# A two-layer graph network on one core: node units centred and scaled whole, and the output stage's counts of units and batches moved

## The chip, the cores and the metric

The kernel runs on one core of a Trainium2 chip. The metric is the device time of one execution in microseconds (us). Three runs of the kernel before took 2278.16 to 2280.99 us, with a median of 2279.05.

## What is computed

100000 nodes with 64 features, 25000 edges (`src`, `dst`, sorted by `dst`). Two residual layers follow one another, each on a normalised and rectified copy of its input:

```
edge_index = stack([src, dst])
h = max(layernorm(x), 0);  x = x + attention(h)
h = max(layernorm(x), 0);  x = x + sage(h)

attention: q = h[src] @ Wq;  k, v = h[dst] @ Wk, h[dst] @ Wv
           a = exp(clip(q . k per head, -10, 10));  norm = segment_sum(a, src)
           out = segment_sum(a / (norm[src] + 1e-8) * v, src)
sage:      h1 = relu(mean of h over edges into a node @ W1l + b1 + h @ W1r)
           out = mean of h1 over edges into a node @ W2l + b2 + h1 @ W2r
```

The layernorm is over the 64 features and has neither scale nor offset, with eps 1e-5.

## The kernel before, in words

The edges lie in 49 rounds (also called batches) of 4 tiles of 128 edges. Edge values go to and from tables in DRAM by indirect DMAs, which POOL (GpSimd) issues: a gather (`gather`, L482) reads 128 rows of a table, a scatter (`scatter`, L493) adds 128 rows to one. Scatters of one round wait until those of the round before have landed (`scattered`), since two in flight could lose a sum. Duplicate keys within a round are summed ahead of the scatter by matmuls with 0/1 tiles (`same`).

Five engines run their own programs, written out in full order, and wait for one another on semaphores. There are three stages:

1. Attention: 49 rounds of 8 gathers of `x` and 4 scatters into `att_sums`.
2. Sage's first layer: 49 rounds of 4 gathers of `att_sums` and 4 scatters into `agg_sums`. POOL gathers round i, then scatters round i - 4 (NB = 4), and scatters the last four rounds behind all gathers. Beside it DVE makes x after the first layer, node chunk by node chunk, and stores it to `x1_dram`.
3. Output: both matrices of the second layer, for the nodes and for a copy of them at the edges.

In the output stage the nodes are 98 units of 1024 (UNITS). For each, SP loads 8 rows of 64 per partition of `x1_dram` into `xa` (a ring of 12) and of `agg_sums` into `cat`. DVE takes mean and squares of each row (`node_statistics`), ACT makes `rstd` of them (`node_rsqrt`), DVE writes (x - mean) * rstd beside the aggregate in `cat` (`node_norm`), as eight tensor_scalars of 64 columns with a scale and a `shift` per row. PE transposes, ACT copies with relu (`group`), PE multiplies by `w1`, ACT applies bias and relu (`hidden`), PE multiplies by `w2r`, and DVE adds the result to x (`output`). A unit is two such groups of 4 tiles; a batch of edges is one more, behind the unit that `EDGE_AT` names, and gives messages: DVE divides them by the count and splits them into three bf16 parts (`message`, L845 to L848), makes the 0/1 tiles (`equal`, L837), and sums the parts (`total`, L854) that PE multiplied (`sum_messages`). POOL scatters these totals into `out` (`scatter_out`).

Rows of `out` must be there ahead of the scatters. The first DIRECT units are stored straight to `out` by SP (`store_direct`), and POOL waits for all of them before its first scatter. For all other units a broadcast of b2 was written in the attention stage. Their values are kept in SBUF (KEPT of them in memory that other stages left or that batches of edges are done with, the LAST in `xa`) and added to `out` by POOL once all messages are scattered, two units to a store of 128 rows of 4 KB (`add`, L580).

The gathers of `agg_sums` for the batches start when sage's last scatter has landed. POOL gathers AHEAD batches first, then half a batch behind each round's scatters, so that batch b is complete behind round 2 (b - AHEAD) + 1. The order of DVE in the output stage is, for each s:

```python
for s in range(ALL):
    total(e of unit s - 2);  node_statistics(s + 2);  output(s - 1)
    message(e of unit s - 1);  equal(e of unit s);  node_norm(s + 2)
```

ACT's is group(s, 0), node_rsqrt(s + 2), group(s, 1), then the group of the batch, each followed by `hidden` of the group before. PE's `node_transposes`, `times_w1` and `second_layer` run one and two groups behind each other. A total may run at most 8 rounds (RING) ahead of the scatters.

Of the kernel before, what the change touches and what calls it, by code (L numbers as in the profile page):

```python
# [6 lines left out]
N, E, D, HEADS, HID = 100000, 25000, 64, 4, 128  # L7
HD = D // HEADS
P = 128
COLS = -(-E // P)  # L10
TILES = 4
ROUNDS = COLS // TILES
# [14 lines left out]
NB = 4  # L27
LEAD = 3
EARLY = range(NB, 2 * NB + 1)
LATE = 3 * NB  # L30
RING = 2 * NB
ZW = TABLE * W // (ROUNDS * P)
ZA = TABLE * D // (ROUNDS * P)
# [14 lines left out]

R8 = 8
UNITS = 2 * (FULL + 1)  # L50
DIRECT = 24
PLACES = 14
KEPT = ROUNDS - 1 + PLACES
LAST = UNITS - DIRECT - KEPT
NX = 12
X_AHEAD = 6
AHEAD = 27

SPREAD = 67
EDGE_AT = [DIRECT - 3 + e * SPREAD // ROUNDS for e in range(ROUNDS)]  # L60
assert DIRECT % 2 == KEPT % 2 == LAST % 2 == NX % 2 == PLACES % 2 == 0 and LAST <= NX and len(set(EDGE_AT)) == ROUNDS


def pieces(j):
# [3 lines left out]
def gnn_kernel(nc, x, src, dst, Wq, Wk, Wv, W1l, b1, W1r, W2l, b2, W2r, out):  # L68
    fp32, bf16, i32 = mybir.dt.float32, mybir.dt.bfloat16, mybir.dt.int32
    ALU, ACT, AX = mybir.AluOpType, mybir.ActivationFunctionType, mybir.AxisListType  # L70
    V, A, T = nc.vector, nc.scalar, nc.tensor

    ctx = ExitStack()
    with ctx:  # L74
        def sb(name, shape, dt=fp32):
            return ctx.enter_context(nc.sbuf_tensor(name, shape, dt))
# [115 lines left out]
        lead = [t[:, 0:TILES * D] for t in sums] + [t[:, n * TILES * D:(n + 1) * TILES * D] for t in same for n in (3, 4)]  # L192
        assert pieces(TILES) == 5 * TILES * D and len(lead) == RING
        sum_row = ring(sb, "sum_row", [P, TILES], i32)

        stats = sb("stats", [P, ROWS, 6])
        mean2 = sb("mean2", [P, ROWS])
# [2 lines left out]
        ssq2 = sb("ssq2", [P, ROWS])  # L200
        logv = sb("logv", [P, ROWS])
        rstd = sb("rstd", [P, ROWS])
        shift = sb("shift", [P, R8])
        both_r = two(sb, "both_r", [P, TILES])
        half_r = two(sb, "half_r", [P, TILES])
        weight = sb("weight", [P, TILES, HEADS])
# [25 lines left out]
        xa = [area[:, n * HALF:(n + 1) * HALF].rearrange("p (r d) -> p r d", d=D) for n in range(NX)]  # L232
        cat = [area[:, (NX + 2 * n) * HALF:(NX + 2 * n + 2) * HALF].rearrange("p (r e d) -> p r e d", e=2, d=D) for n in range(NB)]
# [18 lines left out]
        v_step, a_step = sem("vector_step"), sem("scalar_step")  # L252
# [25 lines left out]
        cat_ready, y_read, msg_ready = sem("cat_ready"), sem("y_read"), sem("messages_ready")  # L278
        catT_done, catT_copied, g_done, g_ready, w2_done = sem("catT_done"), sem("catT_copied"), sem("g_done"), sem("g_ready"), sem("w2_done")
# [18 lines left out]
        def bcast(col, inner):  # L298
            return col.unsqueeze(len(col.shape)).broadcast_to([*col.shape, inner])
# [11 lines left out]
        def node_group(s, q):  # L311
            return 2 * s + len([a for a in EDGE_AT if a < s]) + q
# [17 lines left out]
        def _(sp):  # L330
# [35 lines left out]
            sp.wait_ge(s_b2all, 1)  # L366
            begun = DIRECT
            for c in range(ROUNDS):
# [43 lines left out]
            def load_x1(s):  # L412
                if s >= NX:
                    if s - NX < DIRECT:
                        sp.wait_ge(direct_out[s % NX], 16 * (s // NX))
# [44 lines left out]
        def _(pool):  # L460
# [20 lines left out]
            def gather(to, table, row, s):  # L481
                pool.indirect_dma_start(out=to, out_offset=None, in_=table,  # L482
                                        in_offset=bass.IndirectOffsetOnAxis(ap=row, axis=0)).then_inc(s, 16)
# [15 lines left out]
            def scatter_agg(i):  # L499
                scatter(SAGE + i, agg_sums, lambda j: dst_row[:, i, j:j + 1],  # L500
                        sums[(SAGE + i) % NB][:, 0:TILES * D].rearrange("p (t d) -> p t d", d=D))

            def scatter_out(i):
                scatter(OUT + i, out, lambda n: dst_row[:, i, AT[n]:AT[n] + 1],
                        lead[i % RING].rearrange("p (t d) -> p t d", d=D), round_begun)

# [15 lines left out]
            done = 1  # L522
            for i in range(EARLY.stop + 1, LATE + 1):
                for those in (range(0, 3), range(3, 6), range(6, 8)):
# [3 lines left out]
                    done += 1  # L528
            assert done == LATE + 1 - LEAD
            for i in range(LATE + 1, ROUNDS):  # L530
                pool.wait_ge(h_ready, i - NB + 1)
# [6 lines left out]

            pool.wait_ge(scattered, 64 * SAGE)
            pool.wait_ge(s_z1, 16 * ROUNDS)  # L540
            for i in range(ROUNDS):
                if i >= NB:
                    pool.wait_ge(he_ready, i - NB + 1)
                after_waits()
                for j in range(TILES):
                    gather(att_got[i % NB][:, j, :], att_sums, src_key[:, i, j:j + 1], got_att[i % NB])
                if i >= NB:
                    scatter_agg(i - NB)
            for i in range(ROUNDS - NB, ROUNDS):
                scatter_agg(i)  # L550

            def gather_agg(b, j):
                gather(cat_e[:, b, j, 0, :], agg_sums, src_key[:, b, j:j + 1], got_agg[b % 2])
# [33 lines left out]
            for f in range(LAST // 2):  # L587
# [3 lines left out]
                s = DIRECT + KEPT + 2 * f  # L591
# [7 lines left out]
        def _(dve):  # L599
            steps = 0  # L600

            def mark(ins):
                nonlocal steps
                ins.then_inc(v_step, 1)
                steps += 1
                return steps

            def link(ins):
                dve.wait_ge(v_step, mark(ins))
# [35 lines left out]
            for n in (1, 2):  # L645
                link(V.scalar_tensor_tensor(out=b2sel[:], in0=b2part[:, n, :], scalar=ident[0:3, n:n + 1], in1=b2sel[:],
                                            op0=ALU.mult, op1=ALU.add))
# [38 lines left out]
            def statistics(of, n, negative=False):  # L686
                deviations(of, n, negative)
                V.tensor_tensor(ssq[:, 0:n], ssq2[:, 0:n], diff[:, 0:n], ALU.add).then_inc(ssq_ready, 1)

            def centre(of, to, n):  # L690
                return V.scalar_tensor_tensor(out=to, in0=bcast(mean2[:, 0:n], D), scalar=-0.5, in1=of, op0=ALU.mult, op1=ALU.add)
# [89 lines left out]
            for i in range(ROUNDS):  # L781
# [26 lines left out]
                compare(b)  # L808
                target(b)

            def node_statistics(s):
                dve.wait_ge(x1_in[s % NX], 16 * (s // NX + 1))
                dve.wait_ge(rstd_ready, OUT + s)
                statistics(xa[s % NX], R8, True)

            def node_norm(s):
                dve.wait_ge(rstd_ready, OUT + s + 1)
                link(V.scalar_tensor_tensor(out=shift[:], in0=mean2[:, 0:R8], scalar=0.5, in1=rstd[:, 0:R8],
                                       op0=ALU.mult, op1=ALU.mult))
                if s >= NB:  # L820
                    dve.wait_ge(catT_done, node_group(s - NB, 1) + 1)
                for r in range(R8):
                    ins = V.tensor_scalar(cat[s % NB][:, r, 1, :], xa[s % NX][:, r, :], rstd[:, r:r + 1], shift[:, r:r + 1], ALU.mult, ALU.add)  # L823
                ins.then_inc(cat_ready, 1)

            def output(s):
                dve.wait_ge(w2_done, node_group(s, 1) + 1)
# [22 lines left out]
            def total(i):  # L850
                b = OUT + i
                dve.wait_ge(sum_done, b + 1)
                dve.wait_ge(scattered, 64 * (OUT + max(i - RING + 1, 0)))
                V.reduce_sum(lead[i % RING].rearrange("p (t d) -> p t d", d=D),  # L854
                             PARTS.rearrange("p (t k d) -> p t d k", k=3, d=D), axis=AX.X).then_inc(sums_ready, 1)
# [7 lines left out]
            for s in range(ALL):  # L863
                e = edge_behind(s - 2)
# [6 lines left out]
                e = edge_behind(s - 1)  # L871
                if e is not None:
                    message(e)
                e = edge_behind(s)
# [329 lines left out]
```

## Time and profile before

| | |
|---|---|
| runs, median (lowest to highest) | 2279.05 us (2278.16 to 2280.99) |
| the profiled execution | 2282.81 us, its span 2281.1 us |
| busy in the span | PE 1371.1, DVE 1444.0, ACT 790.7, POOL 1764.9 us |
| data moved | 322.63 MB, 141 GB/s over the span |
| attention, sage, output | to about 790, 1524 and 2281 us |

Times in rows are in us from the start of the span unless they say ns. Durations of one engine overlap a little, since an instruction's end is counted with its write. "[0.30 <-issue]" behind a row is the idle time of the engine ahead of it and what ended it. The issuing of a DMA by POOL has its busy part in the row; the 0.30 us ahead of each belong to it as well.

### The profile page before, as it was taken

The page shows a single profiled execution, that of the slowest core. Times are in us where ns is not written, and L with a number is a line of the kernel's source. Part 1 is how long each engine was busy: PE and PEld are TensorE (multiplying, and loading weights), DVE is VectorE, ACT ScalarE, POOL GpSimd, SP SyncE. Part 2 cuts the span into 40 slices and gives each one's busy share as a digit, 9 for nine tenths or more (in the row PEclk, how much of TensorE's full clock was granted, in tenths as well). Part 3 has the DMA queues.
Part 4 walks back from the last instruction along what each step waited for, and adds up shares of the span by engine and source line. Part 5 has one row for each costly group of instructions (what it writes and reads, how often), then busy time and mean ns, then how long its engine had stood idle before and what let it go on. Part 6 is the DMA issues. An engine that isn't in the chain of part 4 may idle for free. (4 is left out here: it accounts for less than half of the span.)

```text
span 2281.1 us, 29073 instructions
## 1 busy us (share of the span) xinstructions
PE 1371.1 (60%) x7723; PEld 1053.3 (46%) x7723; DVE 1444.0 (63%) x6315; ACT 790.7 (35%) x2160; POOL 1764.9 (77%) x1425
## 2 busy tenths in 40 slices
PE   2466666666667672533333333329999999997730
PEld 1344444444445442533333333326677777776520
DVE  4366555556655554865655656638899999998520
ACT  2556552222222221322222222215555555554420
POOL 7778777777777776888888888867778778787673
PEclk9878777888888875555555555559999999999875
DMA  8944344444444454856566666446665566565489
GB/s 318 347 99 110 88 102 96 102 99 102 111 101 102 99 145 114 242 161 177 156 175 160 176 162 169 109 90 182 176 146 116 120 121 117 118 120 112 72 160 187
DMA packets 307939, 322.63 MB, mean 141 GB/s; under 512 B 210786, under 2 KB 215144, under 8 KB 307778
## 3 DMA queue, kind: packets, MB, share of 16 engines
q1 hardware_dynamic: 177986, 229.54, 30.3%
q0 software_dynamic: 115088, 65.25, 23.9%
q10 hardware_dynamic: 14704, 26.00, 3.6%
q8 instruction: 63, 1.03, 0.2%
q14 instruction: 98, 0.80, 0.1%
HBM read 175.74 MB, written 144.91 MB: 141 GB/s over the span
## 5 line engine op out<-in xcount | busy, mean ns | idle before, releaser
L1021 PE MATMUL bank<-parts,same 128*128 128x64 f32 x980 | 220.5, 422 | 395.8 <-DVE same L657 395.8
L482 POOL DMA_INDIRECT places<-in_x,places x352 | 342.4, 973 | 108.6 <-issue 98.4
L1021 PEld LDWEIGHTS bank<-parts,same 128*128 128x128 f32 x980 | 212.7, 331 | 403.6 <-ACT parts L977 403.6
L493 POOL DMA_INDIRECT agg_sums<-sums,dst_row x196 | 315.6, 1610 | 68.5 <-issue 58.9
L493 POOL DMA_INDIRECT att_sums<-sums,sum_row x196 | 309.9, 1581 | 69.1 <-issue 58.2
L1118 PE MATMUL bank<-catT,w 128*128 128x512 f32 x490 | 263.1, 619 | 10.0 <-ACT catT L996 9.2
L1131 PEld LDWEIGHTS bank<-w2r,gT 128*128 128x128 f32 x1568 | 206.0, 193 | 90.5 <-issue 76.6
L482 POOL DMA_INDIRECT big<-agg_sums,src_key x196 | 191.7, 978 | 62.0 <-issue 56.7
L482 POOL DMA_INDIRECT places<-att_sums,src_key x196 | 191.1, 975 | 61.9 <-issue 52.7
L673 DVE BATCH_NORM_STATS2 stats<-places 128x6 f32<-128x64 f32 x548 | 78.0, 211 | 248.1 <-DMA places<-in_x,places 248.1
L1063 PE MATMUL bank<-big 128*128 128x391 bf16 x392 | 150.4, 384 | 123.7 <-DVE big L745 120.3
L1131 PE MATMUL bank<-w2r,gT 128*128 128x64 f32 x1568 | 200.5, 271 | 0.0
L657 DVE SCALAR_TENSOR_TENSOR same<-key_row,keys_f,bank 128x128 f32<-128x128 f32 (+3 forms) x392 | 190.8, 541 | 13.5 <-DMA key_row<-key_dram 13.2
L996 ACT ACTIVATE catT<-bank 128x512 f32<-128x512 f32 x245 | 144.7, 591 | 151.8 <-PE bank L1100 151.7
L493 POOL DMA_INDIRECT out<-sums,dst_row x100 | 160.4, 1604 | 42.1 <-issue 38.1
L823 DVE TENSOR_SCALAR area<-area,rstd,shift 128x64 f32<-128x64 f32 x784 | 187.1, 342 | 3.6
L493 POOL DMA_INDIRECT out<-same,dst_row x96 | 153.6, 1600 | 42.8 <-issue 40.7
L1021 PE MATMUL bank<-places,same 128*128 128x68 f32 x980 | 144.2, 313 | 63.4 <-DVE places L713 63.4
L990 ACT ACTIVATE gT<-bank,b1c 128x512 f32<-128x512 f32 x245 | 167.7, 685 | 39.2 <-PE bank L1118 33.9
L1021 PEld LDWEIGHTS bank<-places,same 128*128 128x128 f32 x980 | 137.0, 225 | 72.6 <-DVE places L713 72.3
L1049 PE MATMUL bank<-big 128*128 128x392 bf16 x392 | 102.9, 441 | 103.7 <-ACT big L939 80.3
L785 DVE TENSOR_SCALAR z_inv<-places 128x16 f32<-128x16 f32 x49 | 11.6, 236 | 229.2 <-DMA places<-att_sums,src_key 229.2
(142 smaller groups left out, 2890.4 us busy)
## 6 DMA issues: line engine op xcount, KB each, us to landing
att_sums<-places SPq DMA_DIRECT2D x49, 552.5 KB
area<-att_sums SPq DMA_DIRECT2D x49, 544.0 KB, 4.6
agg_sums<-places SPq DMA_DIRECT2D x49, 520.0 KB, 3.0
key_row<-key_dram ACTq DMA_DIRECT2D x98, 256.0 KB
x_dram<-area SPq DMA_DIRECT2D x49, 512.0 KB, 2.7
area<-x_dram SPq DMA_DIRECT2D x98, 256.0 KB, 4.2
area<-agg_sums SPq DMA_DIRECT2D x98, 256.0 KB, 3.5
area<-in_x SPq DMA_DIRECT2D x48, 512.0 KB, 3.4
```

What stands on the lines that cost most here:

```text
L482: pool.indirect_dma_start(out=to, out_offset=None, in_=table, in_offset=bass.IndirectOffsetOnAxis(ap=row, axis=0)).then_inc(s, 16)
L493: pool.indirect_dma_start(out=table, out_offset=bass.IndirectOffsetOnAxis(ap=row_of(j), axis=0), in_=values[:, j, :], in_offset=None, comp ...
L657: ins = V.scalar_tensor_tensor(out=same[b % 2][:, pieces(j):pieces(j + 1)], in0=key_row[b % 2][:, 0:w], scalar=keys_f[:, b, j:j + 1], in1= ...
L673: ins = V.bn_stats(stats[:, r, :], of[:, r, :])
L823: ins = V.tensor_scalar(cat[s % NB][:, r, 1, :], xa[s % NX][:, r, :], rstd[:, r:r + 1], shift[:, r:r + 1], ALU.mult, ALU.add)
L990: A.activation(gT[g % 2][:], G[g % 2], ACT.Relu, bias=b1c[:, 0:1]).then_inc(g_ready, 1)
L996: A.activation(catT[g % 2][:], CATT[:, g % 2, :], ACT.Relu).then_inc(catT_copied, 1)
L1021: ins = T.matmul(to[:, i * width:(i + 1) * width], same[b % 2][:, pieces(j) + i * P:pieces(j) + (i + 1) * P], values[:, j, :], start=(j == ...
L1049: ins = T.matmul(HIST[:, h, 0:HI + 1], low[i % 2][:, t, h * P:(h + 1) * P], high[i % 2][:, t, :], start=(c == 0), stop=(c == COLS - 1))
L1063: T.matmul(HIST[:, c % 2, 0:HI], one, hist_hi[:, h, :], start=(h == 0), stop=False)
L1118: T.matmul(G[g % 2], w1[:], catT[g % 2][:], start=True, stop=True).then_inc(g_done, 1)
L1131: ins = T.matmul(to[:, o:o + D], gT[g % 2][:, t * P:(t + 1) * P], w2r[:], start=not direct, stop=not direct or (q == 1 and t == 3))
```

## The change

`DIRECT` goes from 24 to 26, `KEPT` from 62 to 60, so that `LAST` stays 12 and the stores at the end go from 37 to 36. `AHEAD` goes from 27 to 26. `EDGE_AT` held 21, 22, 23, 25, 26, 27, 29 and so on to 86 (67 units for 49 batches); it now holds 24 to 30 without a gap, then 31, 32, 34, 35, 37 and so on to 90. `node_norm` loses its `shift` and its eight steps: `node_statistics` writes the centred rows in one instruction of 512 columns, `node_norm` multiplies them in place by `rstd` in another. The gathers of sage's last four rounds (THIN) are issued in pairs among the scatters.

```diff
-DIRECT = 24
+DIRECT = 26
-KEPT = ROUNDS - 1 + PLACES
+KEPT = 60
-AHEAD = 27
-SPREAD = 67
-EDGE_AT = [DIRECT - 3 + e * SPREAD // ROUNDS for e in range(ROUNDS)]
+AHEAD = 26
+ALIKE, MORE = 6, 18
+EDGE_AT = [DIRECT - 2 + e + max(e - ALIKE, 0) * MORE // (ROUNDS - 1 - ALIKE) for e in range(ROUNDS)]
...
+THIN, BARE = 4, 2
...
-            for i in range(ROUNDS):
-                if i >= NB:
+            def gather_att(i, those=range(TILES)):
+                if i >= NB and 0 in those:
                     pool.wait_ge(he_ready, i - NB + 1)
                 after_waits()
-                for j in range(TILES):
+                for j in those:
                     gather(att_got[i % NB][:, j, :], att_sums, src_key[:, i, j:j + 1], got_att[i % NB])
+
+            for i in range(ROUNDS - THIN):
+                gather_att(i)
                 if i >= NB:
                     scatter_agg(i - NB)
-            for i in range(ROUNDS - NB, ROUNDS):
-                scatter_agg(i)
+            late = [(i, a) for i in range(ROUNDS - THIN, ROUNDS) for a in range(2)]
+            for r in range(THIN + NB):
+                for i, a in late[len(late) * r // (THIN + NB - BARE):len(late) * (r + 1) // (THIN + NB - BARE)]:
+                    gather_att(i, range(2 * a, 2 * a + 2))
+                scatter_agg(ROUNDS - THIN - NB + r)
...
+            def node_h(s):
+                return cat[s % NB][:, :, 1, :]
             def node_statistics(s):
                 dve.wait_ge(x1_in[s % NX], 16 * (s // NX + 1))
                 dve.wait_ge(rstd_ready, OUT + s)
-                statistics(xa[s % NX], R8, True)
+                statistics(xa[s % NX], R8)
+                if s >= NB:
+                    dve.wait_ge(catT_done, node_group(s - NB, 1) + 1)
+                centred[s] = mark(centre(xa[s % NX], node_h(s), R8))
 
             def node_norm(s):
                 dve.wait_ge(rstd_ready, OUT + s + 1)
-                link(V.scalar_tensor_tensor(out=shift[:], in0=mean2[:, 0:R8], scalar=0.5, in1=rstd[:, 0:R8],
-                                       op0=ALU.mult, op1=ALU.mult))
-                if s >= NB:
-                    dve.wait_ge(catT_done, node_group(s - NB, 1) + 1)
-                for r in range(R8):
-                    ins = V.tensor_scalar(cat[s % NB][:, r, 1, :], xa[s % NX][:, r, :], rstd[:, r:r + 1], shift[:, r:r + 1], ALU.mult, ALU.add)
-                ins.then_inc(cat_ready, 1)
+                dve.wait_ge(v_step, centred[s])
+                V.tensor_tensor(node_h(s), node_h(s), bcast(rstd[:, 0:R8], D), ALU.mult).then_inc(cat_ready, 1)
```

POOL at the end of sage, before: the last five gathers and scatters of a round each, then the other scatters and the gathers of 27 batches.

```order
L482 DMA places<-att_sums,src_key 128x68 x4
L493 DMA agg_sums<-sums,dst_row 101920x64 x4
L482 DMA places<-att_sums,src_key 128x68 x4
L493 DMA agg_sums<-sums,dst_row 101920x64 x4
L482 DMA places<-att_sums,src_key 128x68 x4
L493 DMA agg_sums<-sums,dst_row 101920x64 x20
L482 DMA big<-agg_sums,src_key 128x64 x108
```

And now, from the gathers of round 45 on:

```order
L483 DMA places<-att_sums,src_key 128x68 x2
L494 DMA agg_sums<-sums,dst_row 101920x64 x4
L483 DMA places<-att_sums,src_key 128x68 x2
L494 DMA agg_sums<-sums,dst_row 101920x64 x4
L483 DMA places<-att_sums,src_key 128x68 x4
L494 DMA agg_sums<-sums,dst_row 101920x64 x4
L483 DMA places<-att_sums,src_key 128x68 x2
L494 DMA agg_sums<-sums,dst_row 101920x64 x4
L483 DMA places<-att_sums,src_key 128x68 x2
L494 DMA agg_sums<-sums,dst_row 101920x64 x4
L483 DMA places<-att_sums,src_key 128x68 x4
L494 DMA agg_sums<-sums,dst_row 101920x64 x12
```

The twelve scatters in a row (rounds 46 to 48) were twenty (44 to 48), and the sixteen gathers ahead of them are spread over six rounds.

DVE in a direct unit, before, from the output of the unit three behind to the squares of the next:

```order
L830 TENSOR_TENSOR area<-area,bank 128x512
L818 SCALAR_TENSOR_TENSOR shift<-mean,rstd 128x8
L823 TENSOR_SCALAR area<-area,rstd,shift 128x64 x8
L673 BN_STATS stats<-area 128x6 x8
L677 SCALAR_TENSOR_TENSOR mean<-stats 128x8
```

And now:

```order
L698 SCALAR_TENSOR_TENSOR area<-mean,area 128x8x64
L841 TENSOR_TENSOR area<-area,bank 128x512
L835 TENSOR_TENSOR area<-area,rstd 128x8x64
L680 BN_STATS stats<-area 128x6 x8
L687 TENSOR_TENSOR mean<-stats 128x8
```

The centring (L698) has come in ahead of the output (L841), and one multiplication (L835) stands where `shift` and eight steps stood.

## Rows read from the trace of the kernel before

**Rows 1.** Windows, output stage: busy us (count) by engine, granted clock, DMA share, GB/s
```profile
1700.00:1800.00 100.00, 92.18 (x652) 72.46 (x651) 93.99 (x406) 51.41 (x104) 80.69 (x58) 1.00 0.60 121
```

**Rows 2.** Timeline of POOL, last gather ahead of the first scatter: start us, length us
```profile
1659.60 0.95 POOL L482 DMA_INDIRECT big<-agg_sums,src_key  x1 [0.30 <-issue]
...
1664.98 1.63 POOL L493 DMA_INDIRECT out<-sums,dst_row  x1 [4.43 <-issue]
```

**Rows 3.** Timeline of POOL: first scatters of rounds 45 and 48, first chunk store
```profile
2137.43 1.55 POOL L493 DMA_INDIRECT out<-same,dst_row  x1 [2.29 <-issue]
...
2167.93 1.55 POOL L493 DMA_INDIRECT out<-sums,dst_row  x1 [2.33 <-issue]
...
2179.00 1.55 POOL L580 DMA_INDIRECT out<-places,chunk_row  x1 [3.92 <-issue]
```

**Rows 4.** Windows, the chunk stores at the end
```profile
2200.00:2220.00 20.00, 0.00 (x0) 0.00 (x0) 0.00 (x0) 0.00 (x0) 16.69 (x11) 0.50 1.06 211
```

**Rows 5.** Timeline of DVE, ACT and POOL at the end of sage
```profile
1477.96 0.17 DVE L785 TENSOR_SCALAR z_inv<-places 128x16 f32<-128x16 f32 x1 [5.10 <-DMA places<-att_sums,src_key]
...
1490.03 0.37 ACT L902 COPY sums<-bank 128x256 f32<-128x256 f32 x1 [4.36 <-PE bank L1021]
...
1486.74 1.55 POOL L493 DMA_INDIRECT agg_sums<-sums,dst_row  x1 [2.44 <-DMA agg_sums<-sums,dst_row]
...
1515.29 1.55 POOL L493 DMA_INDIRECT agg_sums<-sums,dst_row  x1 [2.34 <-DMA agg_sums<-sums,dst_row]
```

**Rows 6.** Timeline of PE and DVE in the direct units
```profile
1534.02 0.61 PE L1100 MATMUL bank<-ident,area 128*128 128x128 f32 x4
...
1538.81 0.61 PE L1100 MATMUL bank<-ident,area 128*128 128x128 f32 x4
...
1541.93 1.13 PE L1118 MATMUL bank<-catT,w 128*128 128x512 f32 x2 [0.37 <-ACT catT L996]
...
1536.36 0.69 DVE L830 TENSOR_TENSOR area<-area,bank 128x512 f32<-128x512 f32 x1 [3.01 <-PE bank L1131]
...
1638.28 0.69 DVE L830 TENSOR_TENSOR area<-area,bank 128x512 f32<-128x512 f32 x1 [0.77 <-PE bank L1131]
...
1660.49 0.68 DVE L830 TENSOR_TENSOR area<-area,bank 128x512 f32<-128x512 f32 x1
```

**Rows 7.** Groups by line: count, busy us, mean ns, idle before and releaser
```profile
L823 DVE TENSOR_SCALAR area<-area,rstd,shift 128x64 f32<-128x64 f32 x784 | 187.1, 342 | 3.6
...
L691 DVE SCALAR_TENSOR_TENSOR gT<-mean,places 128x256 f32<-128x256 f32 x49 | 20.5, 417 | 0.0
```

**Rows 8.** Timeline pairs of POOL and DVE; tile out (min/median/max ns); groups by line
```profile
1478.77 1.82 POOL L493 DMA_INDIRECT agg_sums<-sums,dst_row  x1 [0.30 <-issue]
...
1479.06 1.22 DVE L795 TENSOR_TENSOR bank<-area,zn 128x1024 f32<-128x1024 f32 x1
...
1668.80 1.71 POOL L493 DMA_INDIRECT out<-sums,dst_row  x1 [0.30 <-issue]
...
1668.86 1.56 DVE L837 TENSOR_SCALAR same<-key_row,keys_f 128x128 bf16<-128x128 f32 x4
...
L493 POOL DMA_INDIRECT out<-sums,dst_row x100: 1552/1577/1874, 1665.0 to 2173.5; - x100
...
L493 POOL DMA_INDIRECT out<-sums,dst_row x100 | 160.4, 1604 | 42.1 <-issue 38.1
...
L482 POOL DMA_INDIRECT big<-agg_sums,src_key x196 | 191.7, 978 | 62.0 <-issue 56.7 <-DMA big<-agg_sums,src_key 3.5 <-DMA agg_sums<-sums,dst_row 1.9
...
L837 DVE TENSOR_SCALAR same<-key_row,keys_f 128x128 bf16<-128x128 f32 x196 | 67.2, 415 | 0.0
...
L847 DVE TENSOR_TENSOR parts<-parts 128x256 f32<-128x256 f32 x49 | 20.9, 426 | 1.7
```

**Rows 9.** Timeline of PE and DVE at the last batch
```profile
2129.11 1.12 PE L1100 MATMUL bank<-ident,big 128*128 128x128 f32 x4 [10.01 <-POOLq L557]
...
2141.53 0.95 DVE L854 TENSOR_REDUCE sums<-bank 128x256 f32<-128x768 f32 x1
```

More of the change, by code:

```diff
@@ L56 @@
 X_AHEAD = 6
-AHEAD = 27
-SPREAD = 67
-EDGE_AT = [DIRECT - 3 + e * SPREAD // ROUNDS for e in range(ROUNDS)]
-assert DIRECT % 2 == KEPT % 2 == LAST % 2 == NX % 2 == PLACES % 2 == 0 and LAST <= NX and len(set(EDGE_AT)) == ROUNDS
+AHEAD = 26
+ALIKE, MORE = 6, 18
+EDGE_AT = [DIRECT - 2 + e + max(e - ALIKE, 0) * MORE // (ROUNDS - 1 - ALIKE) for e in range(ROUNDS)]
+assert DIRECT % 2 == KEPT % 2 == LAST % 2 == NX % 2 == PLACES % 2 == 0 and LAST <= NX and KEPT <= ROUNDS - 1 + PLACES
 def pieces(j):
@@ L202, in gnn_kernel @@
         rstd = sb("rstd", [P, ROWS])
-        shift = sb("shift", [P, R8])
         both_r = two(sb, "both_r", [P, TILES])
@@ L809, in _ @@
                 target(b)
+            def node_h(s):
+                return cat[s % NB][:, :, 1, :]
+            centred = {}
             def node_statistics(s):
```

## The prediction, made blind

> **What bounds the kernel now.** I read first the windows by stage, then POOL's timeline at the seams of the stages, then PE and DVE there.
>
> In the output stage DVE is busy 94%, PE 92% and POOL 81% of a hundred us [rows 1], and by that view DVE is the bound. The timeline says otherwise. POOL issues the first scatter of the messages at 1664.98, that of round 45 at 2137.43 and of round 48 at 2167.93 [rows 2, 3]: 10.50 us a round up to 45. POOL's own work in such a round is four scatters of 1.60 us and two gathers of 0.98, with 0.30 of issue ahead of each [rows 8]: 10.2 us. So POOL runs at 97% of its own pace, and its 81% is only the issue time that isn't counted as busy. The totals come from DVE far ahead: the last one stands at 2141.53 [rows 9], its scatter at 2167.93. **From 1665 us on the chain is POOL alone**: 49 rounds, a wait of 3.9 us for the last to land, then 37 accumulating stores of whole chunks from 2179.00 on. At the end the DMA engines are full (share 1.06, 211 GB/s [rows 4]); a store is 128 rows of 4 KB, 0.524 MB, so 2.48 us each. 2179.0 + 37 x 2.48 = 2270.8, and with the landings behind it the span ends at 2281.1.
>
> Ahead of 1665 the chain is another. POOL's last gather of the first 27 batches is at 1659.60, and POOL then sits until 1664.98 [rows 2]: it waits for the store of direct unit 23, whose sum DVE makes at 1660.49 [rows 6]. So there PE and DVE are the bound, and before them the last scatters of sage.
>
> **The change, part by part.**
>
> *Sage's last gathers by halves.* Before, all gathers are issued by scatter 44, and the four scatters behind it each wait 2.3 to 2.4 us for the landing of the one before (2.44 and 2.34 us at the first and the last of the four, 1486.74 and 1515.29: rounds of 9.5 us [rows 5]). Now the sixteen gathers of rounds 45 to 48 are split into eight pairs, dealt 1, 1, 2, 1, 1, 2 ahead of scatters 41 to 46. A pair takes 2.6 us with its issue and fills a wait; only scatters 47 and 48 still wait. Two waits less, each 2.1 us over the usual 0.30: **-4.2 us**. Is round 48 then late? Its scatter moves to 1515.3 - 4.2 = 1511.1, and its gathers now end ahead of scatter 46, two rounds of 9.55 earlier, at 1492, and land 1.4 later. From their arrival to its sums in SBUF it takes 1477.96 to 1490.40, 12.4 us [rows 5]. So 1493.4 + 12.4 = 1505.8: 5 us to spare. DVE's and ACT's work ahead of unit 0 moves 15 us later, to 1516, and still ends before the sums of sage are loaded.
>
> *Units centred and scaled whole.* Per unit DVE drops one small step and eight tensor_scalars of 64 columns (187.1 us for 98 units, 1.9 us each [rows 7]) for a centring and a multiplication of 512 columns. Neither is in the trace: the centring of 256 columns takes 0.42, the output's sum of 512 columns, one operand in PSUM, 0.69 [rows 6, 7]. I take 0.6 to 0.7 for each: 0.7 us less a unit. The centring stands ahead of the previous unit's output, where DVE waited for PE anyway. In the direct units this pays: PE alone needs 4.79 us a unit (1534.02 to 1538.81 [rows 6]), but in every second unit ACT's copy comes late (0.37 at 1541.93 [rows 6]), since ACT waits for DVE's squares first. The mean from unit 0 to 20 is (1638.28 - 1536.36) / 20 = 5.10. With the squares 1.2 us earlier ACT is in time, and PE sets 4.79. From 1665 on the same saving lies beside POOL's rounds and is worth nothing.
>
> *26 direct units, first batch beside unit 24, 26 batches ahead.* Two more units must be stored before POOL may scatter. Output 0 moves to 1532.1; 23 x 4.79 gives output 23 at 1642.3. Output 24 comes 5.1 later. Output 25 has a batch inside: before, units 21 to 23 took 22.2 us (1638.28 to 1660.49 [rows 6]), one at 5.1, so 8.5 for each of two with a batch ahead; with 0.4 of DVE's saving left in it, 8.1: 1655.5. From DVE's sum to the scatter is 4.5 us as before (1660.49 to 1664.98): 1660.0. **-5.0 us** for the whole front, sage's 4.2 among them. The five us that POOL saves with 26 batches instead of 27 are not worth anything there: its gathers end at about 1651.4, and it waits nine us. The gathers put off go into rounds 44 and 45, which so far had a landing wait in their place: without gathers three rounds take 30.50 us (2137.43 to 2167.93 [rows 3]), 10.17 each, with them 10.50, so **+0.7** for two. SP's queue meets the two more stores where its own waits are on the same units.
>
> *One unit to each of seven batches, then 42 batches over 60 units.* PE and DVE run ahead of POOL sooner, by eight rounds at most (the ring). Nothing for the chain.
>
> *One store less at the end.* 72 units are added in 36 stores: **-2.5 us** [rows 4].
>
> *What it adds: DVE and POOL in each other's way.* In sage a scatter takes 1.82 us, not 1.55 to 1.6, while DVE multiplies 1024 columns with both operands in SBUF (1479.06, 1.22 us) [rows 8]. In the output stage scatters have a median of 1.577 and a mean of 1.604 [rows 8]; the difference, 0.027 x 196 = 5.3 us, is in the long ones, and those overlap two kinds of DVE work: the 0/1 tiles (67.2 us; the scatter at 1668.80 took 1.71 beside one) and the two subtractions of the split message (20.9 us each, both operands in SBUF; one row stands) [rows 8]. That is 5.3 of 109 us, 5%. The sum with one operand in PSUM and the 64-column steps go with no long ones. The new centring and multiplication have both operands in SBUF: some 70 units fall into POOL's rounds, 70 x 2 x 0.68 = 95 us, at 5% **+4.8 us** on the bound engine. Ends: nothing (the 64-column steps cost none), and 16% (0.25 of the 1.5 us of two multiplications in sage's row), 15 us. I take the 5%, since the nearest rows in length and stage are those of the subtractions.
> The Trainium skill, "SBUF — State Buffer", section "SBUF: two separate sides", has the pair of ports that VectorE and GpSimd share held by an exclusive lock: a VectorE instruction with two SBUF inputs and a GpSimd one that reads SBUF block each other for the whole instruction. By that rule, as an estimate with the 95 us above and POOL's 81%, the price would be 77 us; the rows show a sixteenth of it, so the size is taken from the rows.
>
> **Sum**: -5.0 + 0.7 - 2.5 + 4.8 = -2.0 us. The profiled execution took 2282.81 us (span 2281.1) and goes to 2280.8; it lies 3.8 above the median of the runs, 2279.05, which goes to **2277.0 us**. A measurement of this kernel can tell about 0.2%, 4.6 us, from no change: so the likeliest is a small gain inside it.
>
> **Rivals.**
> 1. *DVE does not disturb POOL.* Then the sum is -6.8, 2272.2 us. For it: the last gather of the first batches, beside 64-column steps, takes 0.95 us [rows 2]. Against it: the 1.82 row. Chance 0.30. If the landing waits between rounds (10.50 against 10.2) also shrink, since DVE is busy less, up to 5 more: 2267. Chance 0.10.
> 2. *The lock is dear* (slower). Place: the 140 new instructions beside POOL's rounds. Price: at the 16% of the sage row 15.2 us, 2279.05 - 6.8 + 15.2 = 2287.4. It decides from 7% of the 95 us on (no gain left), and from 12% on the kernel is slower by over 4.6. Against it: most scatters beside a subtraction are as short as any (median 1.577, mean 1.604). Chance 0.10. The Trainium skill's full lock, as an estimate 77 us, would make it 2349; the rows leave that under 0.01.
> 3. *The last batch comes late.* Batch 48 is now gathered in round 45, not 43. PE has waited for these batches already (10.01 us up to 2129.11), and the total followed its arrival by 13.4 us (2142.5) [rows 9]. Now its last gather ends 10.2 us into round 45 and lands some 1.2 later; 13.4 more make 24.8, and scatter 48 is due three rounds behind the start of 45, at 30.5: 5.7 us to spare. PE comes out of the wait at half clock (its transposes took 1.12 us, later ones 0.61 [rows 6, 9]), as before. Beyond 5.7 us every further one is on the chain; 10 us later makes +4.3, 2281. Chance 0.05, mostly still within 0.2%.
> 4. *The direct units do not speed up* (something else than the squares holds ACT). Then 24 units keep 5.10, +7.4 us: 2284. Chance 0.04.
>
> **Chances.** The forecast has 0.41, with its own range 2274 to 2280 us. Faster by over 0.2%: rival 1 with both forms, 0.40, and 0.03 of the forecast's edge: 0.43. Within: 0.41. Slower: rivals 2, 4 and a part of 3 with other mishaps of the queues, 0.16. The range reaches down to rival 1's farther form and up to rival 4: 2266 to 2284.
>
> **What would show it.** In the changed profile: the first agg gather about 4 us earlier; PE's direct units 4.8 apart; first scatter at about 1660, with nine us of POOL idle ahead; scatters of a mean of about 1.62 us, and the long ones over the new instructions; the first chunk store again at about 2179.5, and 36 of them at 2.48. Wrong if the mean scatter stays at 1.60 (rival 1) or passes 1.65 (rival 2), if POOL waits over 4 us ahead of scatter 48 (rival 3), or if the direct units stay at 5.1 (rival 4).

## The result, and the profile after

The changed kernel took 2294.26 us (median of 4 runs, 2292.58 to 2296.47), the kernel before 2278.61 us (4 runs, 2277.92 to 2280.99) on the same chip: ratio 1.0061, with a 95% interval of 1.0045 to 1.0078. **It is slower by some 15 us** (10 to 18 by the interval). The profiled execution of after has a span of 2292.7 us, 11.6 more than the one of before; that one lay 3.8 us above its median, so the two accounts agree.

The front first. Timelines of DVE (outputs 0, 23, 24 and 25) and of POOL (last early gather, first scatter), after:

```profile
1534.33 0.69 DVE L841 TENSOR_TENSOR area<-area,bank 128x512 f32<-128x512 f32 x1 [3.67 <-PE bank L1142]
...
1644.65 0.69 DVE L841 TENSOR_TENSOR area<-area,bank 128x512 f32<-128x512 f32 x1 [1.18 <-PE bank L1142]
1649.52 0.68 DVE L841 TENSOR_TENSOR area<-area,bank 128x512 f32<-128x512 f32 x1
...
1658.29 0.68 DVE L841 TENSOR_TENSOR area<-area,bank 128x512 f32<-128x512 f32 x1
...
1655.85 0.94 POOL L483 DMA_INDIRECT big<-agg_sums,src_key  x1 [0.30 <-issue]
1662.30 1.70 POOL L494 DMA_INDIRECT out<-sums,dst_row  x1 [5.51 <-DMA out<-area]
```

23 units take 110.32 us, 4.80 each, where they took 5.10 [rows 6]; over 1540 to 1640 PE is busy without a gap:

```profile
1540.00:1640.00 100.00, 100.00 (x608) 69.72 (x608) 73.84 (x336) 59.63 (x126) 76.09 (x79) 1.00 0.70 192
1700.00:1800.00 100.00, 93.50 (x665) 74.18 (x663) 86.38 (x321) 55.66 (x109) 80.15 (x55) 1.00 0.63 124
```

The second line stands beside [rows 1]: DVE fell from 94 to 86%, as the diff says, POOL's share is what it was, and yet 100 us hold 55 of its instructions in place of 58. Each became longer. The first scatter comes 2.7 us earlier than in [rows 2]. From it to the first chunk store it was 514.0 us before [rows 2, 3] and is 530.9 now: 16.9 us more. The timeline of POOL at that end, after:

```profile
2183.20 1.55 POOL L494 DMA_INDIRECT out<-sums,dst_row  x1 [2.29 <-issue]
...
2193.18 2.00 POOL L587 DMA_INDIRECT out<-places,chunk_row  x1 [2.27 <-issue]
```

Behind 2193.18 there are 99.5 us, where there were 102.1. So -2.7 + 16.9 - 2.6 = 11.6, all of the spans' difference, and the question is the 16.9. Groups by line (busy us, mean ns, idle before): the scatters from `same` before (those from `sums` stand in [rows 8]), both groups of scatters after, and the gathers behind the first scatter, before and after:

```profile
L493 POOL DMA_INDIRECT out<-same,dst_row x96 | 153.6, 1600 | 42.8 <-issue 40.7
...
L494 POOL DMA_INDIRECT out<-sums,dst_row x100 | 164.8, 1648 | 45.8 <-issue 37.6
...
L494 POOL DMA_INDIRECT out<-same,dst_row x96 | 160.2, 1669 | 37.4 <-issue 35.0
...
L482 POOL DMA_INDIRECT big<-agg_sums,src_key x88 | 88.8, 1009 | 26.8 <-issue 26.8
...
L483 POOL DMA_INDIRECT big<-agg_sums,src_key x92 | 97.8, 1063 | 28.0 <-issue 28.0
```

The tile `out` of after, its scatters alone (min/median/max ns, first and last start; `same` is the buffer from which every second round's totals come):

```profile
L494 POOL DMA_INDIRECT out<-sums,dst_row x100: 1552/1578/2051, 1662.3 to 2189.2; - x100
L494 POOL DMA_INDIRECT out<-same,dst_row x96: 1552/1583/2371, 1707.3 to 2179.3; - x96
```

The median scatter is as short as before; the mean went from 1602 to 1659 ns and the longest from 1.88 to 2.37 us [rows 8]. A few are hit hard, most not at all. The 196 scatters together are 11.0 us longer, and the 92 gathers beside them 4.9 us (their mean went from 1.009 to 1.063). That is 16 of the 16.9. The rest is the balance of four gathers more (88 before, about 5 us with their issue) and 4.0 us less of waiting for landings, all of that in the last rounds and ahead of the first store: up to round 44 the waits for landings between the rounds come to 11.8 us after and 11.2 before.

### The profile page after: what moved, and what is told of

It is laid out like the page before. It is cut to its first block and busy times, and to the rows that moved or that the text cites. A ratio compares the mean times of both kernels' runs of the same rounds, so it can differ in the third digit from the quotient of the medians.

```text
span 2292.7 us, 28398 instructions
## 1 busy us (share of the span) xinstructions
PE 1367.0 (60%) x7725; PEld 1057.0 (46%) x7725; DVE 1375.1 (60%) x5629; ACT 800.0 (35%) x2160; POOL 1784.0 (78%) x1424
## 5 line engine op out<-in xcount | busy, mean ns | idle before, releaser
L1129 PE MATMUL bank<-catT,w 128*128 128x512 f32 x490 | 257.8, 608 | 0.0
L483 POOL DMA_INDIRECT big<-agg_sums,src_key x196 | 199.3, 1017 | 62.8 <-issue 56.7
L494 POOL DMA_INDIRECT out<-same,dst_row x96 | 160.2, 1669 | 37.4 <-issue 35.0
L913 ACT COPY sums<-bank 128x272 f32<-128x272 f32 (+1 forms) x98 | 37.2, 379 | 328.8 <-PE bank L1032 328.8
```

The source lines that it names most:

```text
L494: pool.indirect_dma_start(out=table, out_offset=bass.IndirectOffsetOnAxis(ap=row_of(j), axis=0), in_=values[:, j, :], in_offset=None, comp ...
L1129: T.matmul(G[g % 2], w1[:], catT[g % 2][:], start=True, stop=True).then_inc(g_done, 1)
```

## The experiments

Each time is given as a ratio to the kernel before, run on the same chip, with its 95% interval. 0.1% is 2.3 us. The median of before differed from chip to chip, from 2278.6 to 2286.1 us. Theory 1 is that DVE's instructions with both operands in SBUF hold POOL's up. Theory 2 is that the new counts and the dense batches make the loss, theory 3 that any DVE instruction of that length does.

**The change with the old eight steps for all units.**
```diff
+WHOLE_UNITS = 0
...
+                if s >= WHOLE_UNITS:
+                    return
...
+                link(V.scalar_tensor_tensor(out=shift[:], in0=mean2[:, 0:R8], scalar=-0.5, in1=rstd[:, 0:R8],
+                                       op0=ALU.mult, op1=ALU.mult))
...
+                for r in range(R8):
+                    ins = V.tensor_scalar(cat[s % NB][:, r, 1, :], xa[s % NX][:, r, :], rstd[:, r:r + 1], shift[:, r:r + 1], ALU.mult, ALU.add)
```


> The change with the eight 64-column steps and the shift put back for all units; counts, order of batches and sage's pairs stay. Theory 1 (instructions with two operands in SBUF hold POOL up, and that is the whole loss): scatters in the output stage come back to a mean of 1.60 us and a round to 10.5; the direct units go back to 5.1 us, so the first scatter comes 7.4 us later than in the change, at about 1670. In all 2281 us. Theory 2 (the new counts and the dense batches cause the longer rounds, by more traffic beside the scatters): rounds of 11.2 stay in the first 27, the scatters' mean stays at 1.65, about 2300 us.

Measured: 1.0016 (1.0003 to 1.003). The scatters' mean went back to 1.600 us. Some 10 us came back, as theory 1 has it. That it is still a little over before is what the direct units cost: they take 5.1 us again and are two more, so the first scatter stands at 1668.85, 3.9 us later than before.

**The hybrid: whole form for units 0 to 27, steps behind.**
```diff
+WHOLE_UNITS = 28
...
+                if s >= WHOLE_UNITS:
+                    return
                 centred[s] = mark(centre(xa[s % NX], node_h(s), R8))
```


> The change with the whole form for units 0 to 27 only, which DVE makes ahead of POOL's first scatter, and the eight steps for the others. Theory 1: direct units at 4.8 us, first scatter at 1662, rounds of 10.5: the front's gain without the loss, about 2274 us, faster than both. Theory 2: 2293 us, as the change.

Measured: 0.9961 (0.9946 to 0.9976), and once more on another chip, where it was

> The hybrid once more, on the same chip as the spaced loads, as their reference: ratio 0.9961 as before, within its interval (0.9946 to 0.9976).

0.9954 (0.9937 to 0.9972). The first scatter is at 1659.44, and the scatters' mean is 1.595 us. The hybrid keeps counts, batches and sage's pairs of the change and beats both kernels: theory 2 falls. Against after its ratio is 1.0% lower, 23 us, for the some 140 instructions that it takes out of POOL's rounds; in the traces its first scatter is 2.9 us earlier and the way from there to the first store 16.4 us shorter (514.5 against 530.9).

**The same instructions, one operand in PSUM.** From unit 3 on the centring and the scaling themselves are left out; what stands in their place reads PE's last result.
```diff
+                    V.tensor_tensor(node_h(s), node_h(s), Y[(s - 3) % 2].rearrange("p (r d) -> p r d", d=D), ALU.min).then_inc(cat_ready, 1)
...
+                    centred[s + 3] = mark(V.scalar_tensor_tensor(out=node_h(s + 3), in0=Y[s % 2].rearrange("p (r d) -> p r d", d=D), scalar=0.0,
+                                                                 in1=xa[(s + 3) % NX], op0=ALU.mult, op1=ALU.add))
```


> The change, but from unit 3 on the two new instructions take their second operand from PSUM (the second layer's result of an earlier unit) in place of mean and rstd, at the same width and length; centring and scaling of these units are left out, and a one-column memset is added. Theory 1 (it is the second operand in SBUF): scatters' mean 1.60, about 2272 to 2276 us. Theory 3 (any long instruction of VectorE beside POOL, wherever its operands lie): as the change, 2294 us.

Measured: 0.9993 (0.9977 to 1.0008), outside of what theory 1 asked for and far from theory 3. The trace tells the two parts: from the first scatter to the first store it takes 514.0 us, as before, with a scatter mean of 1.595; but the first scatter comes at 1665.41 only, 6 us behind the hybrid's. In this edit PE's next product waits for one more DVE instruction, which I take for the reason of the late front. Theory 3 falls: two instructions of 0.68 us to a unit, as many and as long as the change's, cost the rounds nothing once one operand is in PSUM.

**Every centring twice.**
```diff
+                link(centre(xa[s % NX], node_h(s), R8))
                 centred[s] = mark(centre(xa[s % NX], node_h(s), R8))
```


> The change with every centring done twice (the same values again). Theory 1: a third instruction with both operands in SBUF per unit, so half of the loss again: 2300 to 2305 us, and scatters' mean up by 0.02 to 0.03 us. Theories 2: 2294 us, since VectorE has room.

Measured: 1.009 (1.0072 to 1.0108), 2299.49 us; scatters' mean 1.680, median 1.623. The scatters are longer by as much as theory 1 asked; the time is 7 us over the change's, at the low end of the 6 to 11 us that were expected, and by the time alone the two intervals overlap a little.

**One such instruction to a unit.** The centring is left out.
```diff
-                centred[s] = mark(centre(xa[s % NX], node_h(s), R8))
...
+                V.tensor_tensor(node_h(s), xa[s % NX], bcast(rstd[:, 0:R8], D), ALU.mult).then_inc(cat_ready, 1)
```


> The change with one two-operand instruction to a unit in place of two: the centring is left out, and the multiplication reads the loaded rows instead of the centred ones. Theory 1 (a price per instruction): half of about 21 us comes back, 2282 to 2286 us. Rival (the price hangs on the last of the two alone, or on the delay that DVE itself gets): no less than 2290 or down at 2274.

Measured: 1.0014 (1.0002 to 1.0026), scatters' mean 1.625: about half of the loss came back, as theory 1 has it. By none, one, two and three instructions to a unit the ratio is 0.9961, 1.0014, 1.0061 and 1.009: steps of 12, 11 and 7 us for some 70 instructions each, every step uncertain by some 4 to 6 us. In the traces the way from the first scatter to the first store is 514.5, 521.1, 530.9 and 535.3 us, steps of 6.6, 9.8 and 4.4.

**The whole form alone on the kernel before.**
```diff
-                statistics(xa[s % NX], R8, True)
+                statistics(xa[s % NX], R8)
+                if s >= NB:
+                    dve.wait_ge(catT_done, node_group(s - NB, 1) + 1)
+                centred[s] = mark(centre(xa[s % NX], node_h(s), R8))
...
+                V.tensor_tensor(node_h(s), node_h(s), bcast(rstd[:, 0:R8], D), ALU.mult).then_inc(cat_ready, 1)
```


> The kernel before, with the centring and the multiplication in whole form for all 98 units and nothing else of the change. Theory 1 (each DVE instruction of 512 columns with both operands in SBUF costs POOL's rounds about 0.15 us): some 146 of them stand beside the rounds, +22 us; the front gains at most the 4 us that POOL waits ahead of its first scatter, since its 27 batches of gathers end at 1659.6 there; so 2294 to 2300 us. Rival (the counts of units and batches are what makes the loss, or their meeting with the whole form): 2275 to 2283 us. Scatters' mean under theory 1 about 1.65 us.

Measured: 1.0066 (1.0047 to 1.0086), 15 us slower, with a scatter mean of 1.676. So the loss needs nothing but the whole form; the 22 us that I expected for it here were too many.

**Sage's pairs alone on the kernel before.** The diff is that of the change.

> The kernel before, with sage's last gathers in pairs and nothing else of the change. The prediction's term: two landing waits less, -4.2 us at the first gather of agg_sums, and as much at the end: 2275 us. Rival (the stage's seam is held by something else, such as DVE's and ACT's work ahead of unit 0): the first gather comes 2 us earlier or less, 2277 to 2280 us.

Measured: 0.9973 (0.9962 to 0.9983), 6 us faster, 4 to 9 by the interval; the prediction's 4.2 lies at its edge. The first gather of `agg_sums` varies by some us between executions: it stands at 1518.3 to 1524.7, mean 1521.4, in ten traces with the pairs, and at 1524.3 to 1526.7, mean 1525.2, in the four without: 3.8 us.

**The whole form for units 0 to 24 alone, on the kernel before.** The edit is the hybrid's, with WHOLE_UNITS = 25.

> The kernel before, with the whole form for units 0 to 24 alone; counts, batches and sage as before. Nothing of the new form stands beside the scatters' rounds. The direct units should go 4.8 us apart, and the first scatter then waits for POOL's own 27 batches (last gather 1659.6 before) instead of for the stores: -4 us at most, 2275 to 2277 us. Rival (the counts carry no part of the gain of the hybrid, 2273): 2273 us or less.

Measured: 1.0005 (0.9994 to 1.0016): no gain, and the expectation missed. Two reasons stand in its trace. POOL's 27 batches of gathers end at 1663.3 in place of 1660.6, since the new instructions lengthen gathers too, so the first scatter is at 1665.04. And the rounds up to 44 waited 20.2 us for landings, where before waits 11.2. The change with steps throughout had 20.3 us of such waits as well, in an execution that was the slowest of its ten. The first reason alone takes the 4 us that were expected at the front. The second is shown for one execution of each kernel, on different chips; the medians leave room for about 1 us of it, not for 9. Timelines of POOL and SP at the longest of them:

```profile
1896.23 1.55 POOL L494 DMA_INDIRECT out<-same,dst_row  x1 [0.30 <-issue]
1898.09 1.02 POOL L483 DMA_INDIRECT big<-agg_sums,src_key  x1 [0.30 <-issue]
1899.42 1.01 POOL L483 DMA_INDIRECT big<-agg_sums,src_key  x1 [0.31 <-issue]
1903.57 1.62 POOL L494 DMA_INDIRECT out<-same,dst_row  x1 [3.15 <-issue]
...
1896.14 0.37 SPq L424 DMA_DIRECT2D area<-agg_sums  x1
1896.56 0.58 SPq L429 DMA_DIRECT2D key_row<-key_dram  x1
1897.18 0.43 SPq L419 DMA_DIRECT2D area<-x_dram  x1
```

SP issues three loads of 256 KB in some 1.0 us just as POOL issues the last scatter of a round. A theory L follows, that this bunch is what the round then waits behind.

**SP's loads cut down**, on the kernel of the last experiment.
```diff
+                q = P if i < 4 else 16
+                sp.dma_start(key_row[b % 2][0:q], key_row_of(SAGE + i)[0:q]).then_inc(key_row_in[b % 2], 16)
...
+                q = P if s < 30 else 16
+                sp.dma_start(xa[s % NX].rearrange("p r d -> p (r d)")[0:q], unit_of(x1_dram, s)[0:q]).then_inc(x1_in[s % NX], 16)
```


> The kernel before with the whole form for units 0 to 24 (the run whose rounds waited 20 us for landings in sum, against 11 before), and SP's loads of rows and keys cut to 16 of the 128 partitions from unit 30 on, so that each moves 32 KB in place of 256. Left out: the rest of those rows and keys. Theory L (a round waits for a landing when SP's loads of 256 KB are issued together with its last scatter): the landing waits of rounds 1 to 44 fall from 20 to under 7 us in sum, and the time by 8 to 14 us against the same kernel with full loads, ratio 0.994 to 0.997. Rival (the waits come from POOL's own queue, or from its being late itself): they stay at 15 or more, ratio 0.999 to 1.001.

Measured: 0.9944 (0.9927 to 0.996); the landing waits of rounds 1 to 44 fell from 20.2 to 2.6 us. So SP's loads of rows and keys make most of them; the loads of sums (L424) stayed whole. Against 1.0005 the time fell by 0.6%, 14 us, for 17.6 us of waits.

**Totals held to four rounds ahead**, on the hybrid.
```diff
-                dve.wait_ge(scattered, 64 * (OUT + max(i - RING + 1, 0)))
+                dve.wait_ge(scattered, 64 * (OUT + max(i - LAG + 1, 0)))
```


> The hybrid (whole form for units 0 to 27, steps behind), with the totals held to four rounds ahead of the landed scatters in place of eight, so that DVE keeps one phase to POOL from the eighth round on. If the phase of DVE and SP to the rounds is what makes landing waits, those of rounds 8 to 26 (about 6 us) go, and the time falls by up to 6 us against the hybrid's 0.9961, if PE and DVE aren't made late for the last batches. Rival: units fall behind instead, the last totals come late, and scatters 46 to 48 wait: 0.998 to 1.004.

Measured: 1.0008 (0.9993 to 1.0022). The landing waits rose to 21.6 us in place of falling; the first scatter was 4.5 us later than the hybrid's too, of which 4.1 stand at the first gather of `agg_sums` already. The theory of one phase misses: to keep DVE at one distance from POOL doesn't remove the waits. The rival's reason, late last totals, isn't in the trace either (they stand 7 to 17 us ahead of their scatters, as in the hybrid).

**SP's loads of a unit apart**, on the hybrid.
```diff
                 if s + X_AHEAD < ALL:
+                    if s >= DIRECT:
+                        sp.wait_ge(catT_done, node_group(s, 0) + 1)
                     load_x1(s + X_AHEAD)
```


> The hybrid (whole form for units 0 to 27, steps behind), and from unit 26 on SP issues each unit's load of rows only once PE's first group of that unit is copied, some 3 us behind the load of sums and the keys, in place of back to back. Theory L (bunched loads hold the scatters' landings up): the landing waits between rounds, 11.4 us in sum in the hybrid, fall to some 5, ratio 0.993 to 0.995. Rival (the bytes count, not their bunching, or the loads now meet other rounds as often): 10 us or more of landing waits as before, ratio 0.995 to 0.998.

Measured: 0.9967 (0.9954 to 0.998), beside 0.9954 for the hybrid on the same chip; landing waits 10.2 us against 11.4. The load of rows did move, to 5.0 us behind that of sums in the median, from 1.04. The rival holds: cutting the bytes removes the waits, spacing by this step doesn't.

## Why a DVE instruction costs POOL so much or nothing

With the cause found, the two timelines of after were laid side by side. POOL and DVE, three scatters:

```profile
1835.08 2.37 POOL L494 DMA_INDIRECT out<-same,dst_row  x1 [0.30 <-issue]
1835.34 0.68 DVE L835 TENSOR_TENSOR area<-area,rstd 128x512 f32<-128x512 f32 x1
...
1691.18 2.05 POOL L494 DMA_INDIRECT out<-sums,dst_row  x1 [0.30 <-issue]
1691.11 0.68 DVE L835 TENSOR_TENSOR area<-area,rstd 128x512 f32<-128x512 f32 x1
...
1700.98 1.57 POOL L494 DMA_INDIRECT out<-sums,dst_row  x1 [0.30 <-issue]
1701.59 0.68 DVE L698 SCALAR_TENSOR_TENSOR area<-mean,area 128x512 f32<-128x512 f32 x1
```

The first DVE instruction begins 0.26 us behind the scatter's start and ends at 0.94: the scatter is 0.80 us longer than a usual one (1.57). The second begins 0.07 ahead of the scatter's start and ends 0.61 behind it: 0.48 longer. The third begins at 0.61: nothing. Excess and end differ by 0.13 to 0.14 in both. The 196 scatters and 92 gathers of after up to the first store fall into classes by where a 512-column instruction with both operands in SBUF lies. The scatters that meet neither one of these nor a subtraction of the messages from 0.13 to 0.30 us behind their start take 1.583 us in the mean, such gathers 0.999.

| the DVE instruction | scatters, mean us | gathers, mean us |
|---|---|---|
| runs already at the DMA's start, ends over 0.15 us behind it | 34, 1.930 | 10, 1.226 |
| begins 0 to 0.22 us behind the start | 10, 1.631 | 2, 1.004 |
| begins 0.25 to 0.26 us behind the start | 2, 2.370 | 5, 1.701 |
| begins 0.37 to 1.5 us behind the start | 59, 1.586 | 34, 1.001 |

The first class costs 14.1 us in sum and the third 5.1; the others cost next to nothing. So **POOL needs something that DVE holds at an early moment of each DMA, from some 0.14 us behind its start, and waits there for the end of DVE's instruction**; the rest of the 1.57 us can lie beside DVE freely. Why an instruction that begins within the first 0.22 us is nearly harmless (0.19 us at most in after) and one that begins at 0.25 is not, the traces don't show.

Before, the subtractions of 256 columns do the same: the 20 scatters that meet one from 0.13 to 0.30 us behind their start have a mean of 1.723 us, the 176 others one of 1.589. The timelines of POOL and DVE of before, at one of these and at a scatter of sage:

```profile
2057.68 1.88 POOL L493 DMA_INDIRECT out<-same,dst_row  x1 [0.30 <-issue]
2057.62 0.42 DVE L847 TENSOR_TENSOR parts<-parts 128x256 f32<-128x256 f32 x1
...
1046.33 2.32 POOL L493 DMA_INDIRECT agg_sums<-sums,dst_row  x1 [0.30 <-issue]
1046.00 1.22 DVE L795 TENSOR_TENSOR bank<-area,zn 128x1024 f32<-128x1024 f32 x1
```

The multiplication of 1024 columns ends 0.89 us behind the start of sage's scatter, which is 0.75 longer: the same 0.14. And in the run with one operand in PSUM, an instruction of the same 0.68 us that lies as in the second pair above:

```profile
1766.91 1.56 POOL L495 DMA_INDIRECT out<-sums,dst_row  x1 [0.30 <-issue]
1766.84 0.68 DVE L840 TENSOR_TENSOR area<-area,bank 128x512 f32<-128x512 f32 x1
```

The twelve scatters of that run that begin 0.07 us behind such an instruction's start take 1.55 to 1.57 us. The 64-column steps cost as little: in before 55 scatters have one of them at that moment and a mean of 1.585 us, 121 have none and 1.590 (those that meet a subtraction left out). The steps differ from the two new instructions in width and in reading one tensor instead of two; no run separates these.

A price follows, as an estimate from these rows. POOL issues six DMAs in 10.2 us, one in 1.7. A DVE instruction of length t covers such a moment with chance t / 1.7 and then holds POOL for t / 2 on average: t x t / 3.4, for 0.68 us 0.136, for 140 of them 19 us. The DMAs of after are 16 us longer than before's; and in the four runs with one to three such instructions to a unit each added 0.10 to 0.13 us to the DMAs' durations. So the estimate is somewhat high. For the subtractions of 0.42 us it gives 0.05, where before shows 0.036 for each of 98 (scatters and gathers).

The Trainium skill, "SBUF — State Buffer", section "SBUF: two separate sides", says that whichever of the two engines starts first gets the shared pair of ports for its whole instruction. For the second pair the trace agrees: DVE began 0.07 us ahead, and the scatter waited for its end. For the first pair it doesn't, by the starts in the rows: the scatter had begun 0.26 us ahead of DVE, and yet it took 0.80 us longer; the measurement decides. The prediction's estimate from that rule, 77 us, took all of POOL's busy time for time that needs the ports; the third pair shows that it isn't.

## The prediction, step by step

- *What bounds the kernel*: right. POOL alone sets the time from the first scatter on; what DVE saved there (7.6 points of busy share) brought nothing.
- *Front, -5.0*: -2.7 in this profile. Direct units at 4.80 (predicted 4.79), PE bound: right. Two landing waits left in sage: right in kind; the first gather came 2.0 us earlier, not 4.2, in this execution (3.8 over fourteen traces). Output 25 stood at 1658.29 (1655.5), since output 0 was 2.2 us later than the 1532.1 assumed.
- *Stores, -2.5*: -2.6. *Gathers in rounds 44 and 45, +0.7*: the two rounds took 20.4 us before and 21.5 and 21.2 in the hybrid's two traces, +1.1 and +0.7: right.
- *Port price, +4.8*: **the step that failed.** It is 16 us, just above the top of the range that I bounded from sage's row (15 us), and I took the bottom third. Three faults made the 4.8. I spread the long scatters' 5.3 us over 109 us of DVE work, 67 of them 0/1 tiles, where the subtractions alone do half of it: 20 x (1.723 - 1.589) = 2.7 us on 41.8, 6.4%. I carried a share of the time from instructions of 0.42 us to such of 0.68, though the price goes with the length squared: 6.4% x 0.68 / 0.42 = 10.4%, 10 us, with 11.0 measured on the scatters. And I left the gathers out, another 4.9. I chose the nearest rows in stage; the nearer in kind were those of sage, long instructions with long scatters beside them, as at 1046.33. That the 16% of sage's row at 1478.77 comes so near to 16 us is luck: it is a share of the time as well, and of the two multiplications it is the first, of 256 columns, whose end fits the scatter's 0.25 us (it ran from 1478.75 to 1479.16, to 0.39 us behind the scatter's start, and 0.39 - 0.14 = 0.25).
- *Rival 2, the lock is dear*, was what happened, at its price (15.2) and its place. I gave it 0.10, and 2287.4; the rest up to 2294 is the front's 2.3, 0.8 more of the price and the 3.8 us by which the profile of before lay above its median. I took those off the forecast as if the new kernel shared them, and its profile (2294.42) lies at its median.
- *Rival 1*: without the price the sum was -6.8 us; the hybrid measured -9 and -10. So the other terms together were right within some 4 us. *Rival 3* (last batch late) and *rival 4* (direct units at 5.1) did not come. The time, 2294.26, lies beyond the 2284 at which the range ended: the range stopped short of rival 2.

What stays open: why the landing waits are longer in one trace than in another (10 to 22 us up to round 44), and how much of that is the kernel and how much the chip or the execution; what exactly DVE and POOL share at that moment; and whether it is the width or the single tensor operand of the 64-column steps that avoids it, as an operand in PSUM does.

## What to carry to other kernels

When GpSimd issues indirect DMAs on the critical chain, price each long VectorE instruction with two SBUF operands beside it by its length squared over twice the DMAs' spacing, not by a share of its time (somewhat high here, and seen at 0.42 and 0.68 us alone); 64-column steps with one tensor operand or an operand in PSUM cost nothing here, even where they kept VectorE busier. Use the fast form only in the stretch where VectorE is on the chain, as the hybrid does. A median that stays while the mean rises points to few heavy collisions: lay the two timelines side by side and look at the offset.

## What the runs showed of the hardware that was not expected

- A GpSimd DMA issue of 1.57 us was held by VectorE instructions that ran at its start and beyond 0.14 us behind it, or began 0.25 us behind it, by up to 0.80 us (a gather by up to 0.85); what began from 0.37 us on held it by nothing (59 scatters, mean 1.586).
- Eight instructions of 64 columns (1.9 us) beside the rounds disturb less than one of 0.68 us with two SBUF operands (scatters' mean 1.600 against 1.625).
- Cutting SP's loads of rows and keys from 256 to 32 KB took 20.2 - 2.6 = 17.6 us of waits for the scatters' landings out of one kernel. The windows of that kernel with whole loads show a mean of only 111 GB/s over the rounds (busy us by engine, granted clock, DMA share, GB/s):

```profile
1665.00:2145.00 480.00, 419.06 (x2839) 326.78 (x2838) 411.50 (x1772) 228.81 (x457) 377.87 (x268) 0.96 0.58 111
```
